# The last layer of an attention block as one f32 product or as three f16 products of high and low parts

### What is the reference?

```python
def reference(...):
    # L0_xattn_ref: cross attention, 16 heads of 32, layer norms on x and context
    ...
    # L0_ffn_ref
        def _mx_quantize(t, eps=1e-30):
            rows, K = t.shape
            blocks = t.reshape(rows, K // BLOCK_SIZE, BLOCK_SIZE)
            scales = jnp.maximum(jnp.max(jnp.abs(blocks), axis=-1) / FP6_E2M3_MAX, eps)
            q = _nearest_on_grid(blocks / scales[..., None], _GRID)
            return (q, scales)
        ...
        xq, xs = _mx_quantize(x2)
        wq, ws = _mx_quantize(w2)
        xd = (xq * xs[..., None]).reshape(x2.shape)
        wd = (wq * ws[..., None]).reshape(w2.shape)
        out = xd @ wd.T + bias
        return out.reshape(*batch_shape, -1)
    x = x + _L0_xattn_ref(_layernorm(x, axis=-1), ctx_1024, mask_BxS2_bf1, ...)
    x = x + _L0_ffn_ref(_layernorm(x, axis=-1), L0_ffn_weight, L0_ffn_bias)
    return x
```

### Which lines change?

The turned weights and the turned tiles are each kept as two f16 numbers, a high part and a low part, in the bytes that one f32 number took. ScalarE's copy out of PSUM writes the high part, rounded to f16. VectorE reads the same PSUM bank, subtracts the high part and writes the low part. TensorE makes three f16 products (high by high, high by low, low by high) with 12 matmuls where it made one f32 product with 4. The weights are scaled by 64, and the last sum divides by 64. Turned tiles and the last-layer product now wait for the low part (s_tr) instead of the copy (s_tc). VectorE's new operation on tile i-2 stands between the residual of tile i and the quantisation of tile i-1. At the start the four weight tiles are turned into four banks instead of two.

```diff
--- before.py
+++ after.py
@@ -131,7 +131,8 @@
         AO_UNIT = J * HALF // 2
         X1 = R[:, 0:4096].rearrange("p (i d) -> p i d", i=TT)
         XD = [V[:, D * i:D * i + D] for i in range(2)]
-        XDT = [V[:, D * (2 + i):D * (3 + i)].rearrange("p (c t) -> p c t", c=CC) for i in range(2)]
+        XDT = [V[:, D * (2 + i):D * (3 + i)].bitcast(F16).rearrange("p (s c t) -> p s c t", s=2, c=CC) for i in range(2)]
+        WDP = split(WD[:, :, :].rearrange("p c d -> p (c d)"))
         RL = sb("row_sums_inverse", [P, HALF], F32)
         TF = [RL[:, :], sb("tokens_full", [P, HALF], F32)[:, :]]
         TF_FIRST = [V[:, D * i:D * i + D] for i in (6, 7)]
@@ -254,6 +255,7 @@
         s_rn = sem("x1_rstd_made")
         s_tt = sem("quantised_transposed")
         s_tc = sem("quantised_copied")
+        s_tr = sem("quantised_low_part")
         s_ff = sem("ffn_done")
         s_y = sem("y_made")
         s_out = [sem(f"out_stored{i}") for i in range(2)]
@@ -283,7 +285,7 @@
             e.dma_start(split_dram, V[:, 0:3 * CC * D]).then_inc(s_wd, 16)
             e.wait_ge(s_tt, 4)
             tokens(0, x_chunks(0)[:, 0])
-            e.wait_ge(s_tc, 4)
+            e.wait_ge(s_tr, 4)
             e.dma_start(wd_dram, SUMS[4]).then_inc(s_fs, 16)
             e.wait_ge(s_msk, 2)
             e.dma_start(mask_dram, R[0:B, 1024:1024 + C // 2].bitcast(F16)).then_inc(s_mdr, 16)
@@ -640,6 +642,11 @@
             e.wait_ge(s_w, 16 * 3)
             for n in range(4):
                 fp6(XB[0][:, n, :]).then_inc(s_xd, 1)
+
+            for n in range(4):
+                e.wait_ge(s_tc, n + 1)
+                e.scalar_tensor_tensor(WDP[:, 1, :, n * P:n * P + P], PS[:, n, :].rearrange("p (c t) -> p c t", c=CC),
+                                       W_SCALE, WDP[:, 0, :, n * P:n * P + P], ALU.mult, ALU.subtract).then_inc(s_tr, 1)
 
             def queries_tokens(b, calls):
                 yield from norm(0, b, calls[0])
@@ -817,12 +824,19 @@
                 def y_tile(i):
                     e.wait_ge(s_ff, b * TT + i + 1)
                     e.wait_ge(s_fb, b * TT + i + 1)
-                    e.tensor_tensor(X1[:, i, :], bank(4 + i % 2), X1[:, i, :], ALU.add).then_inc(s_y, 1)
-
+                    e.scalar_tensor_tensor(X1[:, i, :], bank(4 + i % 2), 1.0 / W_SCALE, X1[:, i, :],
+                                           ALU.mult, ALU.add).then_inc(s_y, 1)
+
+                def turned_low(k):
+                    e.wait_ge(s_tc, 4 + b * TT + k + 1)
+                    e.tensor_tensor(XDT[k % 2][:, 1], bank(2 + k % 2).rearrange("p (c t) -> p c t", c=CC),
+                                    XDT[k % 2][:, 0], ALU.subtract).then_inc(s_tr, 1)
 
                 for i in range(TT + 3):
                     if i < TT:
                         x1_tile(i)
+                    if 2 <= i <= TT + 1:
+                        turned_low(i - 2)
                     if 1 <= i <= TT:
                         quantise(i - 1)
                     if i == TT + 1:
@@ -843,8 +857,8 @@
                              ACT.Copy, scale=W_SCALE).then_inc(s_wh, 1)
             for n in range(4):
                 e.wait_ge(s_tt, n + 1)
-                e.activation(WD[:, :, n * P:n * P + P], PS[:, n % 2, :].rearrange("p (c t) -> p c t", c=CC),
-                             ACT.Copy).then_inc(s_tc, 1)
+                e.activation(WDP[:, 0, :, n * P:n * P + P], PS[:, n, :].rearrange("p (c t) -> p c t", c=CC),
+                             ACT.Copy, scale=W_SCALE).then_inc(s_tc, 1)
             e.wait_ge(s_mdr, 32)
             for b in range(0, B):
                 def turned(b, c, buf, x_side, ccs=range(CC), full=TF, first_bank=4):
@@ -967,7 +981,7 @@
                         e.wait_ge(s_tt, 4 + b * TT + k + 1)
                         if k >= 2:
                             e.wait_ge(s_ff, b * TT + k - 1)
-                        e.activation(XDT[k % 2], bank(2 + k % 2).rearrange("p (c t) -> p c t", c=CC),
+                        e.activation(XDT[k % 2][:, 0], bank(2 + k % 2).rearrange("p (c t) -> p c t", c=CC),
                                      ACT.Copy).then_inc(s_tc, 1)
                     if i < TT:
                         e.wait_ge(s_rs, call_x1(b, i))
@@ -996,10 +1010,8 @@
             e.wait_ge(s_id, 2)
             for n in range(4):
                 e.wait_ge(s_xd, n + 1)
-                if n >= 2:
-                    e.wait_ge(s_tc, n - 1)
-                turn(bank(n % 2), lambda c: XB[0][:, n, c * P:c * P + P]).then_inc(s_tt, 1)
-            e.wait_ge(s_tc, 4)
+                turn(bank(n), lambda c: XB[0][:, n, c * P:c * P + P]).then_inc(s_tt, 1)
+            e.wait_ge(s_tr, 4)
             e.wait_ge(s_w, 16 * 3)
             for b in range(0, B):
                 def turn_chunk(b, c, first_bank=4):
@@ -1265,17 +1277,17 @@
                 def turn_quantised(k):
                     e.wait_ge(s_xd, 4 + b * TT + k + 1)
                     if k >= 2:
-                        e.wait_ge(s_tc, 4 + b * TT + k - 1)
+                        e.wait_ge(s_tr, 4 + b * TT + k - 1)
                     turn(bank(2 + k % 2), lambda c: XD[k % 2][:, c * P:c * P + P]).then_inc(s_tt, 1)
 
                 def ffn(k):
-                    e.wait_ge(s_tc, 4 + b * TT + k + 1)
+                    e.wait_ge(s_tr, 4 + b * TT + k + 1)
                     if k >= 2:
                         e.wait_ge(s_y, b * TT + k - 1)
                     if k == 0:
                         e.wait_ge(s_fl, b * 16 + 16)
-                    contract(bank(4 + k % 2), lambda cc: XDT[k % 2][:, cc, :],
-                             lambda cc: WD[:, cc, :]).then_inc(s_ff, 1)
+                    contract_split(bank(4 + k % 2), lambda s, cc: XDT[k % 2][:, s, cc, :],
+                                   lambda s, cc: WDP[:, s, cc, :], iter(()), iter(())).then_inc(s_ff, 1)
```

### What does the profiler show before the change?

How to read it: one execution, slowest core, us unless ns; L and a number is a source line. 1 busy time by engine, 2 the same in 40 slices (tenths; PEclk the granted TensorE clock), 3 DMA queues, 4 the chain that set the end, 5 groups by cost and what they waited for, 6 DMA issues and landing times.

```text
span 4390.0 us, 89201 instructions
## 1 busy us (share of the span) xinstructions
PE 4263.7 (97%) x36496; PEld 1482.1 (34%) x36496; DVE 3402.3 (78%) x3967; ACT 2850.7 (65%) x5184; POOL 2936.2 (67%) x1830
## 2 busy tenths in 40 slices
PE   4999999999999999999999999999999999999999
PEld 2322343223432234322342223422234222342223
DVE  5789667886688865889658896689866898668985
ACT  3388844887448864588655886458854688546884
POOL 2199652996539964499534995359953699426993
PEclk9999999999999999999999999999999999999999
DMA  5266742657326573356733566335664366543664
GB/s 182 70 122 128 155 149 61 126 118 191 120 61 128 118 206 103 69 118 125 192 103 77 117 126 185 107 80 120 128 175 109 80 123 130 165 113 77 126 127 110
DMA packets 193708, 539.67 MB, mean 123 GB/s; under 512 B 28737, under 2 KB 102785, under 8 KB 152082
## 3 DMA queue, kind: packets, MB, share of 16 engines
q0 software_dynamic: 43776, 318.79, 36.3%
q1 hardware_dynamic: 149522, 215.17, 15.8%
HBM read 118.32 MB, written 21.01 MB: 32 GB/s over the span
## 4 chain that ended last, share of the span: by engine, by line
PE 70%; POOL 11%; DVE 7%; DMA 5%; issue 3%; ACT 2%; SPq 0%; POOLq 0%; DVEq 0%; ACTq 0%
PE banks L1116 18%; PE banks L1128 16%; PE banks L1024 16%; PE banks L1084 12%; DVE max_parts L664 5%; PE banks L1159 3%; POOL wkT_wvT_wqT L453 3%; DMA sums<-wkT_wvT_wqT 3%; PE banks L1018 3%; PE banks L993 2%; DMA wdT<-wkT_wvT_wqT 2%; POOL values L545 1%; ACT region L894 1%; POOL region L558 1%; POOL region L531 1%
## 5 line engine op out<-in xcount | busy, mean ns | idle before, releaser
L664 DVE TENSOR_REDUCE max_parts<-banks 128x2 f32<-128x1024 f32 x2048 | 2404.5, 1220 | 362.3 <-PE banks L1084 337.4
L894 ACT ACTIVATE region<-banks 128x512 f32<-128x512 f32 x4096 | 2190.0, 609 | 424.9 <-PE banks L1116 364.4
L453 POOL TENSOR_TENSOR wkT_wvT_wqT<-region 128x1024 f32<-128x1024 f32 x528 | 1348.7, 2752 | 447.0 <-PE banks L1128 327.5
L1116 PE MATMUL banks<-queries_stacked,keys_stacked 98*32 98x512 f16 x16384 | 1267.3, 382 | 12.7 <-ACT values L878 6.2
L1128 PE MATMUL banks<-region,values 128*32 128x512 f32 x8192 | 1075.6, 598 | 18.5 <-ACT region L894 14.8
L1116 PEld LDWEIGHTS banks<-queries_stacked,keys_stacked 98*32 98x32 f16 x16384 | 399.8, 95 | 1001.7 <-ACT region L894 625.5
L1084 PE MATMUL banks<-keys_stacked,queries_stacked 33*128 33x512 f16 x4096 | 716.9, 385 | 6.9 <-DVE max_parts L664 3.5
L1024 PE MATMUL banks<-region,wkT_wvT_wqT 128*128 128x512 f16 x2304 | 558.1, 381 | 12.8 <-DMA wkT_wvT_wqT<-weights_split 10.4
L1084 PEld LDWEIGHTS banks<-keys_stacked,queries_stacked 33*128 33x128 f16 x4096 | 183.4, 93 | 616.5 <-issue 376.5
L453 POOL TENSOR_TENSOR sums<-region 128x1024 f32<-128x1024 f32 x144 | 385.7, 2821 | 0.1
L433 POOL TENSOR_TENSOR region<-row_sums_inverse,region 128x512 f16<-128x512 f32 x80 | 93.3, 1166 | 430.4 <-ACT region L857 429.9
(11 more groups left out here) (99 smaller groups left out, 3247.8 us busy)
## 6 DMA issues: line engine op xcount, KB each, us to landing
wdT<-wkT_wvT_wqT POOLq DMA_DIRECT2D x96, 1024.0 KB, 12.2
wkT_wvT_wqT<-wkT_wvT_wqT POOLq DMA_DIRECT2D x80, 1024.0 KB, 7.6
sums<-wkT_wvT_wqT POOLq DMA_DIRECT2D x72, 1024.0 KB, 7.6
wkT_wvT_wqT<-sums POOLq DMA_DIRECT2D x40, 1024.0 KB, 7.5
region<-in_x SPq DMA_DIRECT2D x24, 1024.0 KB, 8.3
wkT_wvT_wqT<-weights_split SPq DMA_DIRECT2D x8, 3072.0 KB, 20.3
keys_stacked<-region SPq DMA_DIRECT2D x384, 64.0 KB, 2.0
keys_stacked<-sums SPq DMA_DIRECT2D x384, 64.0 KB, 2.0
```

The costliest lines, as they stand in the source:

```text
L453: e.tensor_tensor(SUMS[dst][:, half], PR[i][:, half], PR[i + 1][:, half], ALU.add).then_inc(s_pr, 1)
L664: e.tensor_reduce(mpart[:, buf, :, a, t, c], MXB[parity], AX.X, ALU.max).then_inc(s_mxd, 1)
L894: e.activation(PR[u % 4][:, j * HALF:j * HALF + HALF], score_bank(m % NU, kt, j)[0], ACT.Exp, scale=SCALE).then_inc(s_ex, 1)
L1116: mm = e.matmul(dst[HD * t:HD * t + HD, :], KA[0:STR, ds(ka + (j * C + (u + 1) * P + HD * t), HD)], QA[0:STR, ds(qa[j], HALF)], start=True ...
```

### What were the times without the change?

| | us |
|---|---|
| median of 3 runs | 4397.13 |
| lowest and highest run | 4388.42, 4397.69 |
| profiled execution: its own time, as the span of its trace | 4390.0 |

### What was predicted before the run?

Each tail was taken as bound by the VectorE-GpSimd-ScalarE ring, with TensorE slowing four turns. Turns 6.7 us more, 5.0 net of products, 40 us over eight batches, plus 0.7 at the start: 41 us, 4438 us, 8 in 10 between 4417 and 4460.

### Did it help?

New time over old: 1.0104, so slower.

| | before | changed |
|---|---|---|
| median | 4396.71 us | 4442.81 us |
| lowest to highest | 4388.42 to 4397.69 us | 4439.94 to 4443.99 us |
| span of the profiled execution | 4390.0 us | 4438.1 us |

The changed kernel is slower: the ratio is 1.0104, 95% interval 1.0091 to 1.0117, 46.1 us by the medians and 48.1 us between the two profiled spans. Each kernel was timed in four executions here.

A forecast was written before the change was run, and what follows sets the result against it.

The forecast's parts named there:

- copy and subtraction join the ring: Batch tails: ScalarE's turned copy (0.60 us) and VectorE's subtraction (0.69 us) lengthen every turn whole, from 5.84 to 7.1 us.
- the sum of 41 us: Whole kernel: 40 us more over eight batches, net of the cheaper products, plus 0.7 us at the start.
- a turn of 7.1 us: Tail turn between full-size products: 5.84 us as before, plus 0.60 us copy and 0.69 us subtraction.
- TensorE's work for a tile, with a short transpose, fits under the ring: Tail: TensorE's 3.44 + 2.58 us and a short transpose fit under a turn of 7.1 us.
- The product sizes: Last-layer product on TensorE: twelve f16 matmuls at 0.215 us, 2.58 us for 3.44 us, 0.86 us less.
- every turn alike, seven times the same length: Each batch's tail: seven turns of 7.1 us, 49.7 us where 43.0 us stood.
- 1.7 us gained at each end: Batch end: the two last-layer products remaining behind the last tile get shorter, giving 1.7 us.
- 8 x 6.7 = 54 us: Turns of the eight tails: 49.7 us a tail for 43.0 us, 6.7 us more in each batch.
- The 0.7 us at the start: Kernel start: the fourth subtraction delays the stored weights by 0.7 us.
- The other side: Tails: subtraction hides in VectorE's waits, ring stays 5.84 us, 30 us less, 4367 us; chance of over 0.2% faster 0.05.

### Why was the prediction right, and where its steps missed?

**The main cause.** A turn is the time from one of GpSimd's full-size products to the next, and a tail of eight tiles has seven. The ring is the loop through VectorE's quantisation, GpSimd's full size and rstd, and ScalarE's normalisation, which gives the turn its length. VectorE's new subtraction needs ScalarE's copy of the turned tile and stands in VectorE's order ahead of the next tile's quantisation. Before, the turned tiles held this ring up only late in the tail, when VectorE waited for TensorE's product; now it waits for the turned copy in every turn. Seven turns of a tail went from 42.3 to 47.3 us, 37.7 us over the eight batches of the 46.1 us by which the time grew. The same subtraction put behind the quantisation brought the turns back to 41 us a tail and the time from 4442.81 to 4402.11 us. The cheaper product without the subtraction, which leaves the tile's low part out of the result, took 4364.87 us, 33 us less than before.

**Right: slower, near 4438 us, because copy and subtraction join the ring.** The time came out at 4442.81 us, and the sum of 41 us stands beside 46.1 us. That it is so near owes something to two errors that cancelled: the ring grew by less than forecast, and the ends gained nothing.

**Missed: a turn of 7.1 us, 5.84 us as before + 0.60 for the copy + 0.69 for the subtraction.** Both are in it, but a turn that nothing else holds up is 6.22 us. The 5.84 us had a wait in them that I took for work. ScalarE, VectorE and GpSimd in one turn before the change (start us, us, what):

```profile
4341.16 0.82 ACT L974 ACTIVATE values<-region,x_minus_mean_rstd,x_rstd 128x512 f32<-128x512 f32 x1 [4.08 <-POOL x_minus_mean_rstd L540]
...
4342.01 0.69 DVE L612 TENSOR_REDUCE amax<-values 128x16 f32<-128x512 f32 x1 [1.03 <-ACT values L974]
...
4342.31 1.26 POOL L531 TENSOR_TENSOR region<-region,values 128x512 f32<-128x512 f32 x1
...
4342.73 0.87 DVE L614 TENSOR_SCALAR qscale<-amax 128x16 f32<-128x16 f32 x1
```

The scale operation on 128x16 numbers took 0.87 us, and ended at 4343.60 us, when GpSimd's addition of 128x512 numbers, begun 0.42 us before it, ended at 4343.57 us. It took over 0.5 us in 23 of its 68 cases before, and each of the 23 ended 0.03 to 0.04 us after this addition. The last turn of a tail, in which GpSimd has no such addition, took 5.13 us, 0.71 us less than 5.84 us. In the changed kernel the quantisation comes later, GpSimd's addition is over by then, and the same operation took 0.17 us in all 64 tiles. That gives back 0.71 us. The copy and the subtraction add less than their lengths too: in the changed kernel the copy starts 0.09 us before the recorded end of the normalisation, and the quantisation 0.08 us before that of the subtraction. From the start of the normalisation to the start of the quantisation it is 4342.01 - 4341.16 = 0.85 us before and 1698.84 - 1696.90 = 1.94 us in a turn of 6.22 us of the changed kernel, 1.09 us more and not 1.29 us. So 5.84 + 1.09 - 0.71 = 6.22 us, as measured. The Trainium skill, in "SBUF — State Buffer", section "Who interferes with whom", calls the port pair that VectorE and GpSimd share an exclusive lock, taken for a whole instruction by whichever comes first. It counts `tensor_scalar` among the VectorE operations that can take it and `tensor_reduce` among those that never contend on trn2. These rows agree: the tensor_scalar ended only with GpSimd's addition, and the tensor_reduce ahead of it, 4342.01 us, overlapped the same addition and took its usual 0.69 us.

**Missed: TensorE's work for a tile, with a short transpose, fits under the ring.** With 7.1 us for a turn its 0.44 + 3.44 + 2.58 = 6.46 us did fit. Against 6.22 us it does not, and since the ring waits for the turned tile TensorE sets its pace where out projections remain: turns of 6.46 us in the last batch, 6.3 to 6.6 us in the second and third turns of the others. TensorE's share of the growth is the smaller one: in a turn of 6.46 us ScalarE's copy starts 4397.59 - 4396.65 = 0.94 us after the normalisation, and 1697.62 - 1696.90 = 0.72 us in a turn of 6.22 us, so TensorE holds it up by 0.22 us. The first turn, 6.69 us, is as long with the f32 product and has a limit that was not followed. The kernel before with its f32 product and a second VectorE operation that changes no value, in the subtraction's place, shows the same tie at 0.44 + 3.44 + 3.44 = 7.32 us, with 7.3 us measured. The product sizes themselves were right. The Trainium skill, in "FP8 and Floating Point Precision", section "TensorE Precision Notes", counts four passes through the array for a true f32 product where the split one has three terms; the trace agrees, with 3.44 us for four f32 contractions, 16 x 0.215 us, and 2.58 us for twelve f16 matmuls.

**Missed: every turn alike, seven times the same length.** Two turns of each of the first seven tails took 7.63 us. ScalarE in the changed kernel's third batch, with its normalisation of a tile (L988), that of two 128x512 blocks of the next batch's tokens (L879), and the copy of the turned tile (L984), then VectorE's subtraction (L832):

```profile
1675.43 0.81 ACT L988 ACTIVATE values<-region,x_minus_mean_rstd,x_rstd 128x512 f32<-128x512 f32 x1 [4.92 <-POOL x_minus_mean_rstd L542]
...
1675.73 0.60 PE L1007 MATMUL banks<-ident,values 128*128 128x128 f32 x4
1676.15 1.51 ACT L879 ACTIVATE region<-region,minus_mean_rstd,rstd 128x512 f32<-128x512 f32 x2
...
1677.56 0.58 ACT L984 ACTIVATE values<-banks 128x512 f16<-128x512 f32 x1
1678.17 0.69 DVE L832 TENSOR_TENSOR values<-banks,values 128x512 f16<-128x512 f32 x1 [2.33 <-ACT values L984]
```

The next batch's normalisation, 1.51 us, was in nobody's way while the copy was off the ring. Now the copy waits behind it until 1677.56 us, though its transpose was done at 1676.33 us, and the quantisation with it. With that normalisation put one tile later, behind the copy, both turns fell to 6.5 and 6.2 us and the time by 19 us, to 4423.61 us.

**Missed: 1.7 us gained at each end.** The two last products did get 1.7 us shorter, from 9.5 us to 7.8 us between the last full-size product and TensorE's last matmul of the tail. But the next batch's scores came 146.9 us after that full-size product, for 146.2 us before, where the sum had 144.5 us. The kernel without the subtraction had 144.7 us, so the size of the term was right for the product alone. Its reason was not quite: in the third batch the next front starts only 0.84 us earlier there and then waits for GpSimd, not for the product. In the changed kernel two things took the gain back. The subtraction of the last tile holds up the next batch's statistics, which GpSimd's rstd and low parts wait for: in the seventh batch they begin 3886.40 - 3883.37 = 3.03 us after the last full-size product, for 3837.69 - 3836.98 = 0.71 us before, and in the third the next front starts 10.31 us after the full-size product instead of 9.83 us. These statistics, before and changed:

```profile
3837.69 2.46 DVE L574 BATCH_NORM_STATS2 stats<-values 128x6 f32<-128x512 f32 x4
```

```profile
3886.40 2.46 DVE L576 BATCH_NORM_STATS2 stats<-values 128x6 f32<-128x512 f32 x4
```

And the front then starts on a slow clock. Busy time of PE and the others in two stretches of the third batch, before and changed: the last two turns and the first 15 matmuls of the next front (stretch: us, PE busy, PEld, DVE, ACT, POOL busy, PEclk, DMA share, GB/s):

```profile
1660.30:1672.89 12.59, 10.53 (x32) 4.82 (x31) 6.87 (x18) 2.71 (x4) 6.10 (x8) 1.00 0.11 42
1682.72:1685.96 3.24, 3.23 (x16) 1.51 (x16) 1.60 (x3) 1.89 (x4) 0.00 (x0) 1.00 0.56 156
```

```profile
1688.73:1701.17 12.44, 9.74 (x40) 4.97 (x40) 8.13 (x21) 3.93 (x6) 6.10 (x8) 0.76 0.11 43
1711.48:1716.40 4.92, 4.92 (x15) 1.93 (x16) 0.00 (x0) 1.03 (x2) 0.00 (x0) 0.65 0.74 232
```

In the last two turns TensorE was busy 9.74 of 12.44 us in the changed kernel, some of it at half speed, at a granted share of 0.76; before, it was busy 10.53 of 12.59 us at 1.00. Behind a wait of 2.5 us for GpSimd the first 15 matmuls of the front ran at a mean share of 0.65, part of them at 1.2 GHz instead of 2.4, and took 5.08 us for 3.40 us. Between the last full-size product and the next scores five of the seven changed batches have a spell at 1.2 GHz; before there were 0.1 us of it in one batch, and without the subtraction none. Over the whole span 88.7 us were granted at 1.2 GHz for 21.4 us before. The slow clock did not lengthen the turns: the granted share was 0.52 in the sixth turn of the third tail and 1.00 in the seventh, and both took 6.22 us. The Trainium skill, in "TensorE: Matmul & The Clock Gate", section "What's actually happening", calls the slow clock the default state, which activity releases; the trace agrees in this tail: after TensorE had waited 4.39 us for GpSimd, until 1689.84 us, its four transposes took 1.12 us for 0.66 us in the next turn, and the product behind them 4.71 us for 2.75 us.

**The sum again.** Turns: forecast 8 x 6.7 = 54 us, measured 37.7 us. A tail was forecast at 49.7 us for 43.0 us and took 47.3 us for 42.3 us; the 43.0 us had 5.84 us for the last turn, which takes 5.13 us. Ends: forecast 8 x 1.7 = 14 us less, measured 2.5 us more. Both sums come to 40 us. The 0.7 us at the start did not show; the first front took 203.2 us for 204.0 us. What is left of the 46.1 us, some 6 us, was not put down to a cause; single executions of the kernel before differ by up to 15 us, and those of the changed kernel by 4 us.

**The other side** was that the subtraction hides and the time falls to 4367 us. It did not hide in either place tried. But 4367 us is what the product alone is worth, 4364.87 us measured.

### What carries over to other kernels?

An operation that joins two loops costs more than its own time: ask what its input waits for, on every engine back, and put the slowest of those loops in the place of the turn. Here the subtraction of 0.69 us cost 78 us against the same kernel without it, 1.2 us a tile. Moving it behind the quantisation was worth 40 us, and moving a neighbour of 1.5 us on ScalarE 19 us. When a turn is summed from rows, check that no small operation in it is many times its usual length, as that is a wait in disguise and need not survive the change. And a saving on an engine at the end of a stage is real only as far as the next stage's first input comes earlier too.

### What was not expected of the hardware?

- VectorE's 128x16 scale operation took 0.17 us alone and up to 0.90 us beside a GpSimd addition of two 128x512 f32 tiles; over half a microsecond in 23 of 68 cases before, in 32 without the subtraction or with it behind the quantisation, and in none in the changed kernel. An engine that runs late can so be quicker.
- The clock granted to TensorE fell with its waits in the tail: a mean of 0.990 over the span for 0.998, with 88.7 us at 1.2 GHz for 21.4 us, and some 72 of the 88.7 us lie in the tails or between a tail and the next scores. The shorter product alone did not do it, as the kernel with the same short products but no wait for the subtraction had 20.5 us, and the f32 product with the second VectorE operation had 51.2 us.
